# Offset convolution of a deformable conv: from six fp32 products on paired taps to nine fp32r products on high and low parts

## What was changed

A new class `HaloParts` replaces `HaloSlots` in this stage. The pixels are split on VectorE into a high part (the low twelve bits cleared) and the rest; the transposes put the high part of a slot on the lower 64 partitions and the low part on the upper 64. ScalarE alone copies the rows, one wide copy each, as fp32r; ScalarE and VectorE share the edges. The weights are turned onto both halves of the partitions, split the same way, and packed as 64 columns: 27 of the high parts, 27 of the low parts, the rest zeros. Every tap is now one fp32r product, nine for a half row, into 64 rows of PSUM. The product that turns a half row back to pixels takes a stack of two identities instead of one, which adds the two sets of 27 rows. TensorE turns the halo first and the weights after it.

```diff
+class HaloParts:
+        self.parts = [st.sb(f"halo_parts{n}", [P, BX, 2, C]) for n in range(2)]
+        self.xs = st.sb("halo_slots", [P, HI, HJ, P])
+        self.ps = [st.ps(f"halo_turn{n}", [P, 2 * BANK]) for n in range(2)]
...
+    def tensor(self, pe):
+        for i in range(BY):
+            pe.wait_ge(self.split, i + 1)
+            if i >= 2:
+                pe.wait_ge(self.copied[i % 2], i // 2)
+            for j in range(BX):
+                mm = pe.transpose(self.ps[i % 2][:, j * P:(j + 1) * P], self.parts[i % 2][:, j].rearrange("p q c -> p (q c)"), self.ident[:])
+            mm.then_inc(self.turned, 1)
+
+    def _own_row(self, eng, copy, i):
+
+        eng.wait_ge(self.turned, i + 1)
+        flat = self.xs[:, i + 1, 1:1 + BX].rearrange("p j n -> p (j n)")
+        copy(flat.bitcast(F32R), self.ps[i % 2][:, 0:BX * P]).then_inc(self.copied[i % 2], 1)
...
+    def scalar(self, act):
+        copy = lambda out, in_: act.activation(out, in_, ACT.Copy)
+        act.wait_ge(self.zeroed, 4)
+        for i in range(BY):
+            self._own_row(act, copy, i)
+        for copied in self.copied:
+            act.wait_ge(copied, BY // 2)
+        self._edge_row(copy, 0, HI - 2, slice(1, NY), slice(0, NY - 1)).then_inc(self.rows, 1)
+        act.wait_ge(self.rows, 2)
+        self._edge_col(copy, 0, HJ - 2, slice(1, NX), slice(0, NX - 1)).then_inc(self.ready, 1)
+
+    def vector(self, dve, ln=None):
+        for i in range(BY):
...
+            if i >= 2:
+                dve.wait_ge(self.turned, i - 1)
+            x, part = self.xn[:, i * BX:(i + 1) * BX], self.parts[i % 2]
+            high_part(dve, part[:, :, 0], x).then_inc(self.high, 1)
+            dve.wait_ge(self.high, i + 1)
+            dve.tensor_tensor(part[:, :, 1], x, part[:, :, 0], ALU.subtract).then_inc(self.split, 1)
...
+    def taps(self, i, j, slots=1):
+
+        return [self.xs[:, i + y, j + x:j + x + slots, :].rearrange("p j n -> p (j n)") for y in range(3) for x in range(3)]
...
-            halo = HaloSlots(st, xn, ident)
+            halo = HaloParts(st, xn, ident)
...
-            chan = [st.sb(f"offset_channels{n}", [NO, HALF_ROW, P]) for n in range(2)]
+            LOW = C // 2
+            chan = [st.sb(f"offset_channels{n}", [C, HALF_ROW, P]) for n in range(2)]
...
             def _(pool):
-                pool.memset(last_w[:], 0.0).then_inc(s["w_zero"], 1)
+                pool.memset(packed[:], 0.0).then_inc(s["w_zero"], 1)
+                pool.memset(stack_ident[:], 0.0).then_inc(s["w_zero"], 1)
                 pool.memset(taps_w[:], 0.0).then_inc(s["w_zero"], 1)
                 halo.pool(pool)
...
             def _(pe):
+                halo.tensor(pe)
                 pe.wait_ge(s["w"], 16 * 4)
-                for y in range(3):
-                    for x in range(3):
-                        rows = slice(C, P) if x == 1 else slice(0, C)
-                        col = y * 2 * NO + (NO if x == 2 else 0)
-                        pe.matmul(ps_w[0][rows, col:col + NO], off_w[:, y * 3 + x:C * 9:9], ident[0:NO, 0:NO], start=True, stop=True)
+                for k in range(9):
+                    for rows in (slice(0, C), slice(C, P)):
+                        pe.matmul(ps_w[0][rows, k * NO:(k + 1) * NO], off_w[:, k:C * 9:9], ident[0:NO, 0:NO], start=True, stop=True)
...
-                halo.tensor(pe)
-                pe.wait_ge(halo.ready, HaloSlots.READY)
-                pe.wait_ge(s["w_ready"], 1)
+                pe.wait_ge(halo.ready, HaloParts.READY)
+                pe.wait_ge(s["w_ready"], 2)
+                pe.wait_ge(s["w_split"], 5)
...
-                    out = ps_w[n % 2][0:NO, 0:HALF_ROW * P]
-                    taps = halo.taps(i, h * HALF_ROW, HALF_ROW)
-                    for y in range(3):
-                        pe.matmul(out, pair_w[:, y], taps[y][0], start=(y == 0), stop=False)
-                    for y in range(3):
-                        mm = pe.matmul(out, last_w[:, y], taps[y][1], start=False, stop=(y == 2))
+                    out = ps_w[n % 2][0:C, 0:HALF_ROW * P]
+                    for k, rows in enumerate(halo.taps(i, h * HALF_ROW, HALF_ROW)):
+                        mm = pe.matmul(out, packed[:, k].bitcast(F32R), rows.bitcast(F32R), start=(k == 0), stop=(k == 8))
                     mm.then_inc(s["made"], 1)
...
-                        mm = pe.transpose(ps_o[m % 2][:, k * NO:(k + 1) * NO], chan[n % 2][:, j], ident[0:NO, 0:NO])
+                        mm = pe.matmul(ps_o[m % 2][:, k * NO:(k + 1) * NO], chan[n % 2][:, j], stack_ident[:], start=True, stop=True)
...
             def _(act):
+                halo.scalar(act)
                 act.wait_ge(s["w_turned"], 1)
...
+                act.activation(whole[:].rearrange("p k o -> p (k o)"), ps_w[0][:, 0:9 * NO], ACT.Copy).then_inc(s["w_ready"], 1)
...
-                halo.scalar(act)
...
             def _(dve):
                 halo.vector(dve)
+                dve.wait_ge(s["w_zero"], 2)
+                dve.tensor_copy(stack_ident[0:NO], ident[0:NO, 0:NO]).then_inc(s["w_split"], 1)
+                dve.tensor_copy(stack_ident[LOW:LOW + NO], ident[0:NO, 0:NO]).then_inc(s["w_split"], 1)
+                dve.wait_ge(s["w_ready"], 1)
+                high_part(dve, mask[:], whole[:]).then_inc(s["w_split"], 1)
+                dve.wait_ge(s["w_split"], 3)
+                dve.tensor_copy(packed[:, :, 0:NO].bitcast(F32R), mask[:]).then_inc(s["w_split"], 1)
+                dve.tensor_tensor(packed[:, :, LOW:LOW + NO].bitcast(F32R), whole[:], mask[:], ALU.subtract).then_inc(s["w_split"], 1)
```

More of the change, by code:

```diff
@@ L1323, with __init__, pool, _edge_row @@
 HI, HJ = BY + 2, BX + 2
+class HaloParts:
+    PIECE = BX
+    READY = 3
+    def __init__(self, st, xn, ident):
+        self.xn, self.ident = xn, ident
+        self.parts = [st.sb(f"halo_parts{n}", [P, BX, 2, C]) for n in range(2)]
+        self.xs = st.sb("halo_slots", [P, HI, HJ, P])
+        self.ps = [st.ps(f"halo_turn{n}", [P, 2 * BANK]) for n in range(2)]
+        self.zeroed, self.high, self.split, self.turned = (st.sem(f"halo_{n}") for n in ("zeroed", "high", "split", "turned"))
+        self.copied = [st.sem(f"halo_copied{n}") for n in range(2)]
+        self.rows = st.sem("halo_rows")
+        self.ready = st.sem("halo_ready")
+    def pool(self, pool):
+        for edge in (self.xs[:, 0], self.xs[:, HI - 1], self.xs[:, 1:HI - 1, 0], self.xs[:, 1:HI - 1, HJ - 1]):
+            pool.memset(edge, 0.0).then_inc(self.zeroed, 1)
+    def tensor(self, pe):
[10 more added lines that the diff above has]
+        copy(flat.bitcast(F32R), self.ps[i % 2][:, 0:BX * P]).then_inc(self.copied[i % 2], 1)
+    def _edge_row(self, copy, dst, src, to, of):
+        v = self.xs[:, :, 1:1 + BX].rearrange("p i j (b Y X) -> p i j b Y X", b=B, Y=NY)
+        for b in range(B):
+            last = copy(v[:, dst, :, b, to].rearrange("p j Y X -> p j (Y X)").bitcast(F32R), v[:, src, :, b, of].rearrange("p j Y X -> p j (Y X)"))
+        return last
+    def _edge_col(self, copy, dst, src, to, of):
+        v = self.xs[:].rearrange("p i j (b X) -> p i j b X", X=NX)
+        return copy(v[:, :, dst, :, to].bitcast(F32R), v[:, :, src, :, of])
+    def scalar(self, act):
[10 more added lines that the diff above has]
+        for i in range(BY):
+            if ln:
+                dve.wait_ge(ln.ready, ln.slots_ready((i + 1) * BX))
+            if i >= 2:
[4 more added lines that the diff above has]
+            dve.tensor_tensor(part[:, :, 1], x, part[:, :, 0], ALU.subtract).then_inc(self.split, 1)
+        copy = lambda out, in_: dve.tensor_copy(out, in_)
+        for copied in self.copied:
+            dve.wait_ge(copied, BY // 2)
+        self._edge_row(copy, HI - 1, 1, slice(0, NY - 1), slice(1, NY)).then_inc(self.rows, 1)
+        dve.wait_ge(self.rows, 2)
+        self._edge_col(copy, HJ - 1, 1, slice(0, NX - 1), slice(1, NX)).then_inc(self.ready, 1)
+        dve.sem_inc(self.ready, 1)
+    def taps(self, i, j, slots=1):
+        return [self.xs[:, i + y, j + x:j + x + slots, :].rearrange("p j n -> p (j n)") for y in range(3) for x in range(3)]
@@ L2027, in deformable_conv_and_selective_ffn @@
         with Stage(nc, "l3a") as st:
-            halo = HaloSlots(st, xn, ident)
+            halo = HaloParts(st, xn, ident)
             off_w = st.sb("off_w", [NO, C * 9])
             dcn_w = st.sb("dcn_w", [C, C * 9])
-            pair_w = st.sb("pair_w", [P, 3, NO])
-            last_w = st.sb("last_w", [P, 3, NO])
+            whole = st.sb("whole", [P, 9, NO])
+            mask = st.sb("mask", [P, 9, NO])
+            packed = st.sb("packed", [P, 9, C])
+            stack_ident = st.sb("stack_ident", [C, NO])
             off_b = st.sb("off_b", [P, NO])
             HALF_ROW = BX // 2
-            chan = [st.sb(f"offset_channels{n}", [NO, HALF_ROW, P]) for n in range(2)]
+            LOW = C // 2
+            chan = [st.sb(f"offset_channels{n}", [C, HALF_ROW, P]) for n in range(2)]
```

(11 more changed lines are left out.)

## The computation

```python
y = conv_general_dilated(x, w_off, (1, 1), ((1, 1), (1, 1)))   # w_off: (27, 64, 3, 3)
y = y + b_off                                                  # 18 offsets, 9 masks a pixel
...                                                            # bilinear samples at the offsets
v = v * mask
out = einsum('bgckhw,ogck->bohw', v, w_dcn) + b_dcn
```

## The kernel as it stood

| what | value |
|---|---|
| device time, median of 3 | 3813.66 us (3809.26 to 3818.27) |
| profiled execution, its own time | 3818.27 us |
| its span | 3816.3 us |
| PE (TensorE) busy | 2486.0 us (65%) |
| DVE (VectorE) busy | 2332.5 us (61%) |
| ACT (ScalarE) busy | 809.5 us (21%) |
| POOL (GpSimd) busy | 1685.5 us (44%) |

### Profiler output for the unedited kernel

How to read it: one execution, slowest core, us unless ns; L and a number is a source line. 1 busy time by engine, 2 the same in 40 slices (tenths; PEclk the granted TensorE clock), 3 DMA queues, 4 the chain that set the end, 5 groups by cost and what they waited for, 6 DMA issues and landing times. The chain is left out here.

```text
span 3816.3 us, 35587 instructions
## 1 busy us (share of the span) xinstructions
PE 2486.0 (65%) x13568; PEld 1899.2 (50%) x13568; DVE 2332.5 (61%) x2895; ACT 809.5 (21%) x1347; POOL 1685.5 (44%) x1499
## 2 busy tenths in 40 slices
PE   2868996980667889925577777786922555455541
PEld 2757995980333579912254545555312444344441
DVE  5992887120799678843466666664054666666656
ACT  1341553002233145500011111112100111111110
POOL 2000002000788511127677777751037777777730
PEclk7986998995889989957688888887955555555555
DMA  1000000005000011123233343331013333333321
GB/s 28 1 1 10 1 1 11 1 9 63 9 0 0 1 37 34 42 73 105 86 99 108 108 117 111 110 93 28 1 58 101 103 102 102 102 102 102 101 54 25
DMA packets 129052, 213.77 MB, mean 56 GB/s; under 512 B 47102, under 2 KB 83350, under 8 KB 128135
## 3 DMA queue, kind: packets, MB, share of 16 engines
q0 software_dynamic: 62208, 169.95, 15.3%
q1 hardware_dynamic: 66695, 41.81, 5.1%
HBM read 184.97 MB, written 26.69 MB: 55 GB/s over the span
## 5 line engine op out<-in xcount | busy, mean ns | idle before, releaser
L1918 POOL DMA_INDIRECT l3g_rows<-l_table,l_index x648 | 627.8, 969 | 196.9 <-issue 195.9
L1918 POOL DMA_INDIRECT l2f_rows<-l_table,l_index x648 | 617.9, 954 | 197.2 <-issue 189.6
L1968 PE MATMUL l2f_ps_sampled<-l2f_rows,ident 128*128 128x512 f32 (+1 forms) x1152 | 417.5, 523 | 179.0 <-DVEq L1980 146.1
L1648 POOL TENSOR_TENSOR l1w_point<-l1w_hat_x,l1w_hat_a 128x1296 f32<-128x1296 f32 x100 | 291.5, 2951 | 350.8 <-ACT l1w_hat_x L1609 234.2
L1968 PEld LDWEIGHTS l2f_ps_sampled<-l2f_rows,ident 128*128 128x128 f32 x1152 | 214.5, 222 | 385.9 <-issue 199.3
L1693 PE MATMUL l1w_ps_acc<-l1w_part,ident 128*128 128x384 f32 x600 | 236.5, 542 | 200.2 <-DVE l1w_part L1668 200.2
L1936 DVE TENSOR_TENSOR l2f_rows<-l2f_rows,l2f_ps_near_weight 128x2304 f32<-128x2304 f32 x72 | 183.8, 2553 | 268.4 <-DMA l2f_rows<-l_table,l_index 266.8
L1942 DVE TENSOR_REDUCE l3g_sampled<-l3g_rows 128x576 f32<-128x2304 f32 x72 | 293.3, 4073 | 2.5
L1693 PEld LDWEIGHTS l1w_ps_acc<-l1w_part,ident 128*128 128x128 f32 x600 | 118.0, 208 | 318.5 <-DVE l1w_part L1668 223.5
L2215 PE MATMUL l3g_ps_turn<-ident,l3g_sampled 128*128 128x128 f32 (+1 forms) x360 | 95.2, 430 | 214.2 <-DVE l3g_sampled L1942 214.2
L2223 PE MATMUL l3g_ps_out<-l_taps_w,l3g_sampled_t 128*128 128x64 f32 (+1 forms) x720 | 186.2, 431 | 61.3 <-ACT l3g_sampled_t L2261 61.3
(11 more groups left out here) (533 smaller groups left out, 5161.3 us busy)
## 6 DMA issues: line engine op xcount, KB each, us to landing
l2f_rows<-l_table,l_index POOLq DMA_INDIRECT x648
l3g_rows<-l_table,l_index POOLq DMA_INDIRECT x648
l_table<-l2x_xp SPq DMA_DIRECT2D x24, 320.0 KB
l_table<-late_xn SPq DMA_DIRECT2D x24, 320.0 KB
l1w_v_halo<-v_image SPq DMA_DIRECT2D x16, 320.0 KB
l_table<-l1f_next_zeros SPq DMA_DIRECT2D x4, 648.0 KB
load_x_channels<-in_x SPq DMA_DIRECT2D x4, 576.0 KB
v_image<-l1a_v SPq DMA_DIRECT2D x16, 144.0 KB
```

Of the source, the lines that this page charges most:

```text
L1648: pool.tensor_tensor(point[n % 2][:], hat_x[e][:], hat_a[(q * N + d) % 2][:], ALU.mult).then_inc(s["point"], 1)
L1918: pool.indirect_dma_start(out=self.rows[s % NBUF][:, k], out_offset=None, in_=self.table, in_offset=bass.IndirectOffsetOnAxis(ap=self.inde ...
L1968: mm = pe.matmul(out, self.ident[:], self.gather.rows[n][:, points, q * C:(q + 1) * C], start=(q == 0), stop=(q == CORNERS - 1))
```

## A guess before measuring

The prediction took TensorE alone to set the end of the offset convolution's loop, in a serial stage. 46 us off the loop and 5 us off the halo build made 51 us off: 3762 us, range 3750 to 3776.

## On the chip

The edit saved 1.3% of the run time.

The kernel now takes 3763.69 us (median of 4 runs, 3762.61 to 3764.82); the kernel before took 3813.11 us in the same comparison. The ratio is 0.987, with a 95% interval of 0.9852 to 0.9887: it is faster by 49.4 us, or 1.3%.

The account below looks back on a forecast made before the run.

Parts of the forecast that it names:

- The prediction's step: Offset convolution loop: TensorE alone sets the end; 384 columns take 0.17 us per fp32r product, against two fp32 records of about 0.33.
- The loop: 46 us forecast: Loop of 24 half rows of the offset convolution: each 1.93 us shorter, 46 us off.
- A half row was forecast at 2.35 us: In the loop: nine fp32r products 1.55 us, six turn records 0.7, a little for switching; 4.3 us warm before.
- The build of the halo: 5 us forecast: Halo build before the loop: rows from about 2653 us, then edges and weights' split, ending near 2672 instead of 2677.
- four edge copies fewer: Halo build: four edge copies fewer follow, within the 5 us off; but ScalarE copies all twelve rows alone.
- the halo no longer waits for the weights' load: Halo build: no wait for the weights' load before its first turn, a reason within the 5 us off.
- The sum of 51 us: Whole kernel: 46 us off the loop and 5 us off the halo build, giving 3762 us.
- The risk that did not come: Loop: TensorE stays at 1.2 GHz, 4.5 us a half row, halo 5 us later: 3822 us; chance of slower 0.02.

## Review

### Why the prediction was right, and where single sizes were off

**The main cause.** The kernel became faster because the products of the offset convolution are fp32r. With the new structure kept and only the type of its nine products set back to fp32, the loop took 164.0 us instead of 60.9, and the kernel 3862.92 us instead of 3763.69. With only the type of the six old products, and of the copies that feed them, changed in the kernel before, its loop took 37.4 us instead of 105.4, and the kernel 3745.03 us. The prediction's step, that TensorE alone bounds this loop and that an fp32r product costs about a quarter of an fp32 one, was shown by both: an fp32 product of 384 columns occupies TensorE with two records 0.32 us apart, 0.64 us in all, an fp32r product with one of 0.17 us, both at 2.4 GHz.

**The loop: 46 us forecast, 44.5 measured.** A half row was forecast at 2.35 us and takes 2.48 us. The products start 0.17 us apart, as forecast; the changes between products and turns and the turns themselves were sized too small. From the first product to the first turn 1.71 us pass, where the forecast had 1.55 for the products and 0.1 for the change, and the turns fill 0.77 us instead of 0.7. The 0.13 us too few, 24 times, are 3.1 us.

Another 1.3 us went the other way, in a part that the forecast left out: it took the difference of two half rows at 2.4 GHz, 4.28 and 2.35 us, without the first and last half rows of the loops. The old loop takes 2.7 us more than 24 x 4.28, the new one 1.4 us more than 24 x 2.48. About 0.9 us of this difference is the clock, which is 1.2 GHz at the start of both loops. These are windows of the kernel before, whose loop starts at 2677.43 us, and of the kernel after, whose loop starts at 2669.29 us (length, busy us and instructions of PE, PEld, DVE, ACT and POOL, granted clock, DMA share, GB/s):

```profile
2681.00:2682.00 1.00, 1.00 (x3) 0.27 (x2) 0.00 (x0) 0.00 (x0) 0.00 (x0) 0.50 0.00 0
2682.00:2682.50 0.50, 0.50 (x3) 0.14 (x2) 0.00 (x0) 0.00 (x0) 0.00 (x0) 0.68 0.00 0
```

```profile
2672.00:2672.50 0.50, 0.50 (x3) 0.33 (x2) 0.00 (x0) 0.06 (x1) 0.00 (x0) 0.50 0.00 0
2672.50:2673.00 0.50, 0.50 (x4) 0.40 (x3) 0.00 (x0) 0.42 (x1) 0.00 (x0) 0.88 0.00 0
```

Up to its first turn the old loop needs 10.26 us and the new one 4.76; at the spacing of their later rows the same records would take 7.85 and 3.26 us (an estimate). Most of the rest is a wait of 0.28 us for the last copy at the end of the old loop. 46.3 less 3.1 plus 1.3 is the measured 44.5.

**The build of the halo: 5 us forecast, 8.3 measured.** This term was mis-sized. The loop was expected to start at 2672 us and starts at 2669.3, 23.05 us after the stage opens instead of 31.4. The forecast let the rows start at 2653 us, and they start 1.2 us earlier; it gave the twelve rows 10.8 us (0.9 a copy), and they take 13.05, as ScalarE waits between them; it left 8.2 us for the edges and the split of the weights, and they take 4.4. The errors in the rows and behind them ran against each other. The forecast also counted four edge copies fewer; it is eight, five of them on ScalarE. By the two traces, counted from the opening: the first row is copied after 5.6 us instead of 10.0, which saves 4.4; the twelve rows take 13.05 us instead of 16.5, which saves 3.4; the edges behind them take 2.6 us instead of 4.9; the split of the weights, which now stands last, costs 1.8. Each old row was three copies, 1.14 us on ScalarE or 1.32 us on VectorE in turn, and each engine then sat idle for some 1.3 to 1.5 us until TensorE had refilled its buffer, which took it 1.2 us and eight records. A new row is one copy of 0.81 us and a refill of 0.87 us and six records. So one ScalarE alone, at 1.92 us for two rows, is faster than the two engines were at 2.62; no run shows how much of that is the wide copy and how much the shorter refill. That the halo no longer waits for the weights' load was a right reason: with the weights turned first again, the loop started 26.2 us after the opening, so that order is worth 3.1 of the 8.3 us.

**Where luck helped.** The sum of 51 us stands close to the 52.8 us that the stage lost partly because the terms missed in opposite directions: the loop was given 1.8 us too much and the build 3.3 us too little.

**The risk that did not come.** The way to a slower kernel was a TensorE that stays at 1.2 GHz. The forecast held it unlikely because the clock had risen within 4 us in the old loop; by the trace that took longer, as it was still at 0.50 at 2682 us, 4.6 us after the loop's start. In the new loop it left 0.50 after some 3.3 us, and behind the first 4.70 us it was 1.00 to the end; TensorE had no idle time there, as each half row's products run while ScalarE copies the one before in 0.48 us. The time forecast for this way does not quite follow from its terms: 24 half rows of 4.5 us are 2 us more than the loop's 106, which with 5 us of the halo makes 3821 us, not 3822.

**What the structure costs.** The high and low parts are not what makes the kernel faster: against the plain fp32r version of the old loop, which leaves out the low parts, they cost 60.9 - 37.4 = 23.5 us of loop, of which the shorter build gives 8 back. The whole kernel took 3763.69 us against 3745.03 for that version.

**What stays open.** The profiled spans differ by 54.1 us and the medians by 49.4. The stage itself differs by 52.8 us. The profiled execution of the kernel before was with 3818.27 us the longest of its four; the runs do not say which stretches elsewhere vary between executions.

### What to carry to other kernels

Where TensorE is busy all the time on fp32 products, count records: an fp32 product took nearly four times an fp32r one (0.64 and 0.17 us), so even half again as many fp32r products on high and low parts took 60.9 us where the fp32 loop took 105.4. Ask whether the low parts are needed at all before paying for them, as they were 23.5 us here. In front of such a loop, let the work that needs no load start first, which was worth 3.1 us here. A few wide copies on one engine, with a shorter refill on TensorE, did the rows in 13.05 us where many narrow ones on two engines took 16.5; which of the two did more is not shown.

### What the runs showed of the hardware

A split on VectorE can be held up by fills on GpSimd. In the kernel after, the second of twelve equal splits took 4.46 us; from the third on each took 0.36 us or less. Its timeline (start us, us):

```profile
2647.07 0.56 DVE L1393 TENSOR_TENSOR l3a_halo_parts<-late_xn,l3a_halo_parts 128x384 f32<-128x384 f32 x1
...
2647.31 4.48 POOL L1345 MEMSET l3a_halo_slots<- 128x1024 f32 x4
...
2647.54 4.46 DVE L84 TENSOR_SCALAR l3a_halo_parts<-late_xn 128x384 int32<-128x384 int32 x1
```

The split started when the first of four fills was running and ended at 2652.00 us, 0.21 us after the last of them; it got in between none of the four. The subtraction (TENSOR_TENSOR), which ran into the same fills, took its usual 0.56 us. With the fills on VectorE itself, no split took over 0.36 us. With the weights turned first again, the split was held just as long, 0.9 us past the end of TensorE's wait for the stage's loads, so it was not the loads. The Trainium skill, "SBUF — State Buffer", section "Who interferes with whom", says that a tensor_scalar in a two-port mode and a GpSimd instruction exclude each other at the SBUF port pair that they share, the one issued later waiting for the whole of the other, and that an operation with two SBUF inputs is held up only by a GpSimd instruction that reads SBUF. The trace agrees on both, with 4.46 us against 0.35 and 0.56 us against 0.56, though no row shows the mode in which the split ran.

It cost little here, some 1.2 us: with the weights turned first, when the held split delayed no copy, the twelve rows took 11.9 us instead of 13.05. ScalarE's first row had to wait for the same fills anyway, until 2651.82 us; behind it ScalarE waited 1.60 us for the second row, which the held split had delayed. Moving the fills to VectorE took that wait away and still started the loop 1 us later, at 24.05 us instead of 23.05 after the opening, since the same fills, 0.91 and 1.34 us each, then stood ahead of the first split.
